# GpSimd clears a stage's semaphores inside the next stage instead of between two meetings of all engines

## The edit

`stage` no longer clears at its end. It leaves its semaphores in a list, and `programs`, which stands where each stage opened its block, has GpSimd clear them ahead of its own program for the next stage, after the next stage's semaphores have been allocated. The second meeting falls away, but for one after the last stage, where the clear stays between two meetings. The meeting at the end of each block stays.

```diff
@@ stage @@
         yield sb, sem
-    nc.clear_and_free_semaphores(sems)
-    nc.all_engine_barrier()
+    FINISHED.extend(sems)
+
+
+@contextmanager
+def programs(nc):
+
+
+    if FINISHED:
+        nc.clear_and_free_semaphores(list(FINISHED))
+        FINISHED.clear()
+    with nc.Block() as block:
+        yield block
+
+
+FINISHED = []
@@ build @@
     ctx = ExitStack()
+    FINISHED.clear()
     with ctx:
...
         if upto >= 9:
             gyro_sum(nc, A, m)
+        nc.clear_and_free_semaphores(list(FINISHED))
+        FINISHED.clear()
+        nc.all_engine_barrier()
@@ prologue, build_adjacency, overflow_edges, conv_layer, gyro_sum @@
-        with nc.Block() as block:
+        with programs(nc) as block:
```

## The computation

```python
edge_index = jnp.stack([src, dst])
h = jnp.maximum(_layernorm(x, axis=-1), 0.0)
x = x + _L0_gnn_ref(h, edge_index, edge_type_5, ...)   # 3 layers: mean by type, einsum('nrd,rde->ne'), root, bias
h = jnp.maximum(_layernorm(x, axis=-1), 0.0)
x = x + _L1_gnn_ref(h, edge_index, ...)                # sum over both directions, two products
h = jnp.maximum(_layernorm(x, axis=-1), 0.0)
x = x + _L2_gnn_ref(h, edge_index, ...)                # 2 layers: mean of the neighbours, two products
h = jnp.maximum(_layernorm(x, axis=-1), 0.0)
x = x + _L3_gnn_ref(h, edge_index)                     # Moebius sum of every node's messages, edge after edge
```

## The kernel as it stood

| | |
|---|---|
| median of three runs | 3351.47 us |
| profiled execution, its own time | 3349.02 us |
| span of its trace | 3346.8 us |
| VectorE busy | 2007.4 us, 60% |
| TensorE matmul busy | 1830.0 us, 55% |
| GpSimd busy | 1111.9 us, 33% |
| ScalarE busy | 740.8 us, 22% |
| mean granted TensorE clock | 0.720 |

### One profiled run, no edit

The page is one execution under the profiler, slowest core; times in us unless marked ns, Lnnn a source line. Parts: engine busy times, 40 slices in busy tenths (PEclk is TensorE's granted clock), DMA queues, the critical chain, the costliest instruction groups (busy, mean ns, idle before and its releaser), DMA issues. The chain is left out here.

```text
span 3346.8 us, 43120 instructions
## 1 busy us (share of the span) xinstructions
PE 1830.0 (55%) x12048; PEld 1010.8 (30%) x12048; DVE 2007.4 (60%) x9226; ACT 740.8 (22%) x1618; POOL 1111.9 (33%) x1136
## 2 busy tenths in 40 slices
PE   2699997999889998999968788000000000000000
PEld 1455554555535554555544344000000000000000
DVE  7777774576534442111135323268888988889886
ACT  1477771000000000001001101022222222222322
POOL 6720000000000002300000004677777777777751
PEclk8555557999989999999989799555555555555555
DMA  3256668999698885988678357322222222222210
GB/s 105 100 245 257 263 263 309 334 331 318 222 316 275 273 276 167 337 274 274 222 236 254 102 183 251 87 54 55 55 54 55 54 55 55 55 54 55 51 39 15
DMA packets 332361, 584.29 MB, mean 175 GB/s; under 512 B 29681, under 2 KB 303407, under 8 KB 325783
## 3 DMA queue, kind: packets, MB, share of 16 engines
q1 hardware_dynamic: 289094, 489.50, 42.2%
q0 software_dynamic: 39168, 90.90, 10.5%
q10 hardware_dynamic: 3920, 2.03, 0.2%
HBM read 454.84 MB, written 127.54 MB: 174 GB/s over the span
## 5 line engine op out<-in xcount | busy, mean ns | idle before, releaser
L1159 PE MATMUL bank<-l_slot,parts 128*128 128x512 f16 (+1 forms) x6300 | 1240.9, 356 | 69.3 <-DMA l_slot<-adj 47.7
L1542 POOL DMA_INDIRECT g_ring<-table,g_source x764 | 726.2, 951 | 262.4 <-issue 235.0
L1159 PEld LDWEIGHTS bank<-l_slot,parts 128*128 128x128 f16 x6300 | 555.5, 99 | 685.2 <-DMA l_slot<-adj 50.0
L736 PE MATMUL bank<-b_hot_code_b,b_hot_low_b 64*128 64x125 f16 x3136 | 380.5, 402 | 38.8 <-DVE b_hot_code_b L672 17.3
L1283 DVE SCALAR_TENSOR_TENSOR l_acc<-bank,rcnt,l_acc 128x128 f32<-128x128 f32 x300 | 85.4, 344 | 493.4 <-PE bank L1170 493.2
L1199 ACT ACTIVATE l_sums<-bank,unscales 128x512 f32<-128x512 f32 (+1 forms) x126 | 79.8, 633 | 1315.7 <-PE bank L1159 1315.7
L647 ACT ACTIVATE b_batch<-bank 128x1000 f16<-128x1000 f32 x316 | 295.9, 1002 | 122.1 <-PE bank L736 121.7
L1604 ACT ACTIVATE parts<-g_ring,g_c 128x128 f32<-128x128 f32 x764 | 227.4, 386 | 413.3 <-DVE g_c L1762 413.3
L736 PEld LDWEIGHTS bank<-b_hot_code_b,b_hot_low_b 64*128 64x128 f16 x3136 | 238.0, 148 | 181.1 <-ACT b_batch L647 68.6
L1778 DVE SCALAR_TENSOR_TENSOR bank<-bank,g_ab,parts 128x128 f32<-128x128 f32 x876 | 242.6, 351 | 57.3 <-ACT parts L1604 51.7
L1380 POOL DMA_DIRECT2D sum_adj<-l_total x14 | 11.9, 852 | 716.9 <-DVE l_total L1273 716.9
(11 more groups left out here) (279 smaller groups left out, 2035.1 us busy)
## 6 DMA issues: line engine op xcount, KB each, us to landing
l_slot<-adj SPq DMA_DIRECT2D x90, 1664.0 KB, 7.5
l_slot<-adj SPq DMA_DIRECT2D x90, 1536.0 KB, 7.0
adj<-b_batch SPq DMA_DIRECT2D x49, 2000.0 KB, 8.4
l_slot<-sum_adj SPq DMA_DIRECT2D x18, 1664.0 KB, 9.4
l_slot<-sum_adj SPq DMA_DIRECT2D x18, 1536.0 KB, 9.5
g_ring<-table,g_source POOLq DMA_INDIRECT x764, 2.5
sum_adj<-l_total POOLq DMA_DIRECT2D x6, 1664.0 KB
l_column<-sum_adj SPq DMA_DIRECT2D x6, 1664.0 KB, 11.9
```

The costliest lines, as they stand in the source:

```text
L736: last = pe.matmul(area(v, j)[:, n * P:n * P + C], hot_low[rows, k % 2, :, i], hot_code[rows, k % 2, :, i], start=True, stop=True)
L1159: one = pe.matmul(bank, now[:, a, part, :], slot[hb % slots][:, 0:n, (a - a0) * NB:(a - a0 + 1) * NB], start=(k == 0 and a == 0 and part = ...
L1542: pool.indirect_dma_start(l.ring[:, k, t, :], None, table, bass.IndirectOffsetOnAxis(l.source[:, k, t:t + 1], 0)) \
```

## Measured

The kernel needs nearly the same time, 0.18% less.

| | kernel before | changed kernel |
|---|---|---|
| median | 3353.47 us (20 runs) | 3347.39 us (20 runs) |
| lowest to highest | 3347.35 to 3359.71 us | 3341.85 to 3352.40 us |
| ratio to before | | 0.9982, 95% interval 0.9975 to 0.9990 |
| profiled execution, its own time | 3349.02 us | 3347.60 us |
| span of its trace | 3346.8 us | 3346.0 us |

The change saves 6.1 us at the medians; the interval of the ratio allows 3.4 to 8.4 us. The two profiled executions differ by only 1.4 us, so the gain can't be read off one pair of spans. It has to be found at the boundaries, where the instructions take nearly the same time in every trace.

What follows compares the result with a forecast made beforehand. Between stages neither arithmetic nor transfers bind: drained engines wait for GpSimd to drain, clear and meet. Savings of 2.7, 1.8, 0.65 and 0.2 us sum to 5.35 us; expected 3346 us, 3341 to 3351 us for 8 in 10.

Steps and rivals of the forecast that it cites:

- a gain of 5.35 us: Sum over the boundaries into convolution layers, overflow stages, adjacency stage and last stage: 5.35 us, or 0.16%.
- its three outcomes: Whole kernel's time: faster by more than 0.2% (6.7 us), chance 0.33; within it, 0.61; slower, 0.06.
- a clear with its meeting holds all engines for 0.45 us: At a boundary between stages: drain and clear about 0.2 us, the meeting 0.25 us, together about 0.45 us.
- into a convolution layer all of it goes: At six entries SyncE's first transfer leads and GpSimd has nothing to do at first: 0.45 us saved each, 2.7 us.
- into an overflow stage only 0.3 us is saved: At six entries GpSimd's clear makes it last to the meeting: about 0.3 us saved each, 1.8 us.
- 0.65 us goes ahead of the adjacency stage: Into the adjacency stage: the longest clear, 375 ns, goes out of VectorE's way, saving 0.65 us.
- the last stage gains 0.2 us with GpSimd leading: Into the last stage: GpSimd's gathers lead, with the clear still ahead of them; 0.2 us saved.
- the last boundary would stay as it was: After the last stage: the second meeting stays and the boundary is left as it was.
- the strongest way to end slower: Interleaved sets: twenty semaphores cleared singly, 1.4 us at seven entries GpSimd leads, some 10 us more, near 3358 us.
- a meeting is worth 0.25 us: At the first two boundaries after 528 us: the meeting's part of the 0.45 us is 0.25 us.

## Review

### Why the prediction was right, and where it missed

**The main cause.** The change is 6.1 us faster (3353.47 to 3347.39 us, ratio 0.9982, 0.9975 to 0.9990) because 14 boundaries between stages have lost a second meeting of all engines behind the clear. With that meeting put back behind the clear, and all else as changed, the kernel took 3354.73 us, ratio 1.0003 to the kernel before. With it put back ahead of the clear, so that only the meeting returned, it took 3352.57 us beside 3346.62 us for the changed kernel. The starts of the first instructions behind the boundaries, with the length of the overflow stages, account for 5.03 to 5.52 us of the 6.1.

**The forecast time and the sum.** The prediction said 3346 us from a measured 3351.47, a gain of 5.35 us, and that the gain would lie just inside 0.2%. The gain was 0.18%. The likeliest of its three outcomes, within 0.2%, is the one that came. The near hit of the sum is in part luck: the boundaries into the adjacency stage, the layers and the overflow stages gave 6.14 us where 5.15 were foreseen, and the last stage and the last boundary, foreseen at 0.2 us and nothing, lost 0.33 and 0.29 us.

**That a clear with its meeting holds all engines for 0.45 us, and that into a convolution layer all of it goes.** Right, and a little low: SyncE's first transfer began 0.56 to 0.58 us after the block's meeting (once 1.07) and begins 0.07 to 0.08 us after it now, so 0.5 us goes six times. The prediction had 2.7 us for these six; the traces show 3.0 us, 3.5 us with the one long gap. With the clear made twenty times more inside the next stage these starts stayed where they were, 0.07 us after the meeting, so GpSimd's clear is off the path there. That GpSimd has nothing to do at first in these layers is not so in two of the six: there its first operation came 0.57 and 0.60 us after the meeting before the change and comes at 0.33 and 0.36 us now. With the added clears it came at 3.1 us, and the sum of the six layers did not grow.

**That into an overflow stage only 0.3 us is saved, since GpSimd becomes the last to arrive.** Right in mechanism and size. In the changed kernel, at the overflow stage after the first convolution layer, GpSimd begins its drain 0.2 us after TensorE (925.2 and 925.0 us), where TensorE had been the later by 0.3 us. The six stages with the boundaries ahead of them went from 12.05 to 10.09 us: 1.96 us against the 1.8 foreseen. With the clear made twenty times more they took 36.4 us, so the clears are paid there.

**That 0.65 us goes ahead of the adjacency stage, with the longest clear of 375 ns.** The size was close, 0.72 us. Its reason was wrong: the 375 ns belong to the clear after the last stage, which the change leaves in place, and the clear at this boundary takes 268 ns. The prediction's row for the clears gave a shortest, a median and a longest, and the longest was given to the wrong boundary. The clear ahead of the adjacency stage, in the kernel before:

```profile
L73 POOLq EVENT_SEMAPHORE_RANGE_CLEAR  x1: 268/268/268, 110.2 to 110.2; - x1
```

**That the last stage gains 0.2 us with GpSimd leading.** This step failed. Its first gather came 9.02 us after the meeting before the change and 9.35 and 9.34 us after it in the two traces of the changed kernel: 0.3 us lost. GpSimd started its register loads 0.12 us earlier, as expected. Then the trace shows a stop of 0.38 us between two of its instructions, where the kernel before has 0.03 us, and one load of 447 ns where its counterpart took 288 (the next one is 282 ns where its counterpart took 392). The stop stands at the same instruction in both traces of the changed kernel. With the second meeting put back behind or ahead of the clear, and the set still cleared in two pieces, it is absent, and the first gather came at 9.14 and 9.29 us. So neither the new numbers nor the second piece is enough to bring it; what causes it no run here settles. That the gather leads is borne out: with the clears made twenty times more it came 4.9 us later, and the last stage took 1233.0 us from meeting to meeting instead of 1228.2 and 1227.8. The lost 0.3 us itself doesn't show in that length, which was 1229.0 us before the change and 1231.0 us in both kernels with the meeting put back.

**That the last boundary would stay as it was.** Also not quite: it went from 0.84 to 1.13 us, since its set is now cleared in three pieces with a drain each. That is the first step of what the prediction had named as the strongest way to end slower: interleaved numbers, cleared piece by piece. The interleaving came, but with 23 pieces instead of 15 clears, and not with every semaphore apart. Its price lies in that 0.29 us and in the second piece, about 0.2 us with its drain, ahead of GpSimd's program in five overflow stages and the last stage.

**That a meeting is worth 0.25 us.** In the place it had, behind a clear, this was right: from the end of the clear to SyncE's release it is 0.23 and 0.24 us at the first two boundaries after 528 us, and the other engines' drains were done while GpSimd drained and cleared. A meeting by itself takes more: ten of them added at each of 14 boundaries cost 46.3 us, 0.33 us for one of 140. So the 0.5 us of a boundary doesn't split into two prices that stand each for themselves. With the meeting alone put back, the gaps from the block's meeting to SyncE's second release sum to 4.96 us, where clear and meeting together had 8.1 us.

**What a meeting costs beyond its instructions.** GpSimd's drain and two semaphore instructions for a meeting sum to 68 ns (34, 17 and 17), and meetings in a row come every 330 ns. The Trainium skill, in "Perfetto Trace Analysis", section "Sequencer-only Instruction (DRAIN, etc)", says that the profile reports such an instruction from its start to its end, and leaves out both its wait and the time that a semaphore takes to reach the others. By that, the time between the 68 and the 330 ns would lie in what is left out, and the trace agrees in so far as it has no instruction of GpSimd's there; no run here parts it further.

The Trainium skill, in "Runtime: NRT & Kernel Launch", section "The ~15µs preamble/postamble breakdown", puts the walk of a launch's barrier over five engines at about 355 ns. That is another meeting than this one, and the 330 ns measured here are near to it.

### What to carry to other kernels

Price a boundary by the time from the release of the first meeting to the first instruction that leads the next stage, and look for each stage at which engine that is. Housekeeping given to an engine that leads was paid here, and given to one that waits anyhow it was free: twenty added clears at each boundary cost 27.5 us inside the stages and, with one boundary more, 52.6 us between meetings. Two meetings in a row are worth merging only by the count of boundaries; here 14 of them gave 0.18%.

### What the runs showed of the hardware

A clear's length follows the number of semaphores in its range: 8 took 69 ns, 16 took 112 to 115 ns, 43 took 268 ns and 63 took 375 ns (counted in the stages' code), which is close to 5.6 ns for each and some 25 ns beside. A split range therefore costs little in clearing (the 23 clears of the changed kernel take 2.6 us in all, the 15 of before took 2.4) and more in the drain of 61 to 107 ns that comes with each added piece.

The instruction streams stop now and then where nothing is waited for that the trace shows: one of the boundaries before took 0.99 us instead of 0.49, and one of 14 lone meetings 0.67 us instead of 0.33. They are not all chance: the stop of 0.38 us ahead of SyncE's drain that makes the 0.67 stands at the same boundary in the kernel before and in both kernels with the second meeting put back. Such stops are as large as what the change saves at one boundary, so it takes the sum over all of them, and medians over many runs, to see it. The bodies of the stages also vary: the six convolution layers summed to 1573.3 us in the trace of before and to 1577.1 us in that of the changed kernel, which hid most of the gain in that one pair of spans. Over the eight traces they lie between 1571.9 and 1578.6 us, without the second meetings.
